# One fold of the statistics a unit instead of two in a group norm and 7x7 convolution kernel

**Trace summary.** One profiled execution on the slowest core, in us unless ns is written; L12 is line 12 of the kernel. 1 busy time (PEld: TensorE's weight loads), 2 busy tenths in 40 slices (PEclk: granted clock), 3 DMA queues, 4 the chain that ended last, 5 costly groups with the idle time before them and its releaser, 6 DMA issues.

```text
span 308.8 us, 9928 instructions
## 1 busy us (share of the span) xinstructions
PE 291.3 (94%) x3527; PEld 198.9 (64%) x3527; DVE 259.9 (84%) x426; ACT 208.0 (67%) x328; POOL 142.8 (46%) x256
## 2 busy tenths in 40 slices
PE   6955997999999999999999999999999999999991
PEld 3733675666666666666666666666666666666681
DVE  4599688989899898989898989989898989897241
ACT  3687676869687695959686968769595968470300
POOL 6134628273645455372828364545546282825000
PEclk9897999999999999999999999999999999999997
DMA  8968735699999999999999999999999986769605
GB/s 143 152 128 201 174 91 139 155 217 210 232 207 229 242 207 229 213 233 221 211 216 226 221 216 214 210 223 236 224 209 232 204 196 164 174 164 232 150 2 107
DMA packets 128383, 59.10 MB, mean 191 GB/s; under 512 B 122196, under 2 KB 122196, under 8 KB 128356
## 3 DMA queue, kind: packets, MB, share of 16 engines
q1 hardware_dynamic: 115268, 24.90, 45.1%
q0 software_dynamic: 9312, 33.04, 41.2%
q10 hardware_dynamic: 3776, 0.80, 1.4%
HBM read 12.88 MB, written 12.85 MB: 83 GB/s over the span
## 4 chain that ended last, share of the span: by engine, by line
PE 89%; DVE 3%; DMA 2%; POOL 2%; issue 2%; ACT 0%; DVEq 0%; POOLq 0%; ACTq 0%
PE ps_eo L898 29%; PE ps_x L898 21%; PE ps_s L898 21%; PE ps_y L898 14%; DMA xb<-xs 1%; DMA wnat<-L_conv_weight 1%; PE ps_eo L862 1%; POOL xb L782 1%; DVE xs L532 1%; PE ps_x L862 1%; DVE e L489 1%; PE ps_stat L828 1%; POOL xn L794 1%; PE ps_x L845 1%; DVE sums L681 0%
## 5 line engine op out<-in xcount | busy, mean ns | idle before, releaser
L782 POOL DMA_DIRECT2D xb<-xs x192 | 93.7, 494 | 132.1 <-DVE xs L532 126.2
L898 PE MATMUL ps_eo<-xs,w 128*64 128x392 f16 (+2 forms) x576 | 98.2, 323 | 0.1
L898 PE MATMUL ps_eo<-xb,w 128*64 128x392 f16 (+2 forms) x576 | 98.0, 323 | 0.0
L898 PEld LDWEIGHTS ps_eo<-xs,w 128*64 128x64 f16 x576 | 61.6, 109 | 26.7 <-DVE part L536 0.4
L898 PE MATMUL ps_s<-xb,w 128*64 128x392 f16 (+2 forms) x396 | 70.6, 328 | 3.2 <-DMA xb<-xs 3.2
L898 PE MATMUL ps_s<-xs,w 128*64 128x392 f16 (+2 forms) x396 | 70.7, 328 | 1.8 <-ACT m L378 1.8
L898 PE MATMUL ps_x<-xb,w 128*64 128x392 f16 (+1 forms) x402 | 69.2, 324 | 0.0
L898 PE MATMUL ps_x<-xs,w 128*64 128x392 f16 (+1 forms) x402 | 69.1, 324 | 0.0
L898 PEld LDWEIGHTS ps_eo<-xb,w 128*64 128x64 f16 x576 | 61.5, 109 | 1.8
L898 PEld LDWEIGHTS ps_s<-xs,w 128*64 128x64 f16 x396 | 43.2, 110 | 21.3 <-ACT m L378 2.2
L372 ACT ACTIVATE xs<-e 128x900 f16<-128x900 f32 x48 | 45.9, 956 | 13.2 <-DVE e L489 11.5
(11 more groups left out here) (100 smaller groups left out, 416.2 us busy)
## 6 DMA issues: line engine op xcount, KB each, us to landing
xb<-xs POOLq DMA_DIRECT2D x96, 168.8 KB, 3.8
xb<-xs POOLq DMA_DIRECT2D x96, 166.9 KB, 3.7
xraw<-x SPq DMA_DIRECT2D x124, 98.0 KB, 4.5
out<-result SPq DMA_DIRECT2D x120, 98.0 KB, 3.9
xraw<-x ACTq DMA_DIRECT2D x4, 98.0 KB, 4.1
out<-result SPq DMA_DIRECT2D x4, 56.0 KB, 2.3
out<-result ACTq DMA_DIRECT2D x4, 56.0 KB, 2.4
out<-result SPq DMA_DIRECT2D x4, 42.0 KB, 2.5
```

What stands on the lines that cost most here:

```text
L782: pool.dma_start(dst[32 * g:32 * g + 32, 0:run - line * past], src[32 * f:32 * f + 32, line * past:run]).then_inc(shifted[par][b], DMA)
L898: last = pe.matmul(into[p:p + HALF, :, 0:PER * wide], w[:, n // 2, s, q, t, :], moving.rearrange("p n q m -> p n (q m)"), start=fresh and ...
```

**Timings so far.**

| | before |
|---|---|
| median time of 3 runs (range) | 309.46 us (308.39 to 315.23) |
| time of the profiled execution | 310.6 us |
| its span | 308.8 us |
| mean granted TensorE clock | 0.982 |
| PE (TensorE) busy | 291.3 us, 94% of the span |
| DVE (VectorE) busy | 259.9 us, 84% |
| ACT (ScalarE) busy | 208.0 us, 67% |
| POOL (GpSimd) busy | 142.8 us, 46% |
| PE's share of the chain that ended last | 89% |

**Computes.**

```python
def construct_kernel(weight, P):
    Hk, Wk = DILATED_KS                      # (7, 7)
    ...
    for di, dj, frac in corners:
        kern = kern.at[:, cidx, ih + di, iw + dj].add(weight * frac[None], mode='drop')
    return kern

def _gn(v, G=32, eps=1e-05):
    ...
    m = jnp.mean(g, axis=(2, 3, 4), keepdims=True)
    s = jnp.var(g, axis=(2, 3, 4), keepdims=True)
    return ((g - m) / jnp.sqrt(s + eps)).reshape(v.shape)

x = x + _L0_conv_ref(_gn(x), L0_conv_weight, L0_conv_P, L0_conv_bias)   # padding 3, bias added
```

**Modification.** The variance fold of unit u+2 and the mean fold of unit u+3 become one matmul group over all four columns of `moments`, ahead of stream 5. ScalarE takes the sums of unit u+3 between the squares of unit u+2 and the second seed of unit u, with one `high` copy ahead of them. VectorE makes the negated mean of unit u+3 behind the variance of unit u+2. Units 0 to 3 keep a fold of the mean of their own; in unit 1 the fold of the mean of unit 3 and the joined fold (variance of unit 3, mean of unit 4) both stand.

```diff
--- before.py
+++ after.py
@@ -37,6 +37,7 @@
 OUTS = 7
 PARTS = ((0, 8), (8, ROWS))
 NEWTON = 4
+SEPARATE = 3
 DMA = 16
 LOAD = PER * GROUPS * DMA
 SHIFTS = GROUPS * DMA
@@ -191,10 +192,10 @@
             return LOAD * nth + (LOAD // PER if r == 0 else LOAD)
 
         def mean_fold(u):
-            return 2 * u + 1
+            return 2 * u + 1 if isinstance(u, int) and u <= SEPARATE else u + SEPARATE + 1
 
         def var_fold(u):
-            return 2 * u + 2
+            return 2 * u + 2 if isinstance(u, int) and u < SEPARATE else u + SEPARATE + 2
 
         def put(queue, u, par, m, g):
             queue.dma_start(dram_rows(out, u, m, g),
@@ -399,14 +400,18 @@
                 seed(u, h, 0, first)
                 if stats:
                     squares(u + 2, (h + 2) % RING)
+                if nxt:
+                    high(u + 1, a, *BATCHES[2], first=first)
+                if early:
+                    sums(u + 3, (h + 3) % RING, nth)
                 seed(u, h, 1, first)
                 if nxt:
-                    for batch in BATCHES[2:]:
-                        high(u + 1, a, *batch, first=first)
+                    high(u + 1, a, *BATCHES[3], first=first)
                 if stats:
                     root(u + 2)
-                if early:
-                    sums(u + 3, (h + 3) % RING, nth)
+                if nxt:
+                    high(u + 1, a, *BATCHES[4], first=first)
+                    high(u + 1, a, *BATCHES[5], first=first)
                 if stats:
                     normalise(u + 2, (h + 2) % RING)
 
@@ -582,14 +587,14 @@
                         add(two_phases(result[:, par, PLANE * m + SIDE * a:PLANE * m + SIDE * b], 1),
                             pair_of((ps_y, ps_x)[h])[:, line * a + m:line * b:PER], part[:, 1, line * a + m:line * b:PER])
 
-            def step(u, h, nth, nxt, stats):
+            def step(u, h, nth, nxt, stats, early):
                 a = 1 - h
                 if nxt:
                     odd_differences(u + 1, a)
                     differences(u + 1, a)
                 if not isinstance(u, int) or u:
                     outs_4(u - 1, a)
-                if stats:
+                if isinstance(u, int) and u == SEPARATE - 2:
                     mean(u + 2, h)
                 if nxt:
                     low(u + 1, a, *BATCHES[0])
@@ -602,6 +607,8 @@
                 outs_1(u)
                 if stats:
                     spread(u + 2)
+                if early:
+                    mean(u + 3, a)
                 if nxt:
                     low(u + 1, a, *BATCHES[3])
                 if stats:
@@ -731,13 +738,13 @@
             low(1, 1, *BATCHES[4])
             low(1, 1, *BATCHES[5])
             outs_3(0)
-            step(1, 1, 0, True, True)
+            step(1, 1, 0, True, True, True)
             with dve.Fori(1, UNITS // 2 - 2) as it:
                 for h in range(2):
-                    step(it * 2 + h, h, it, True, True)
+                    step(it * 2 + h, h, it, True, True, True)
             for h in range(4):
                 u = UNITS - 4 + h
-                step(u, u % 2, u // 2, u + 1 < UNITS, u + 2 < UNITS)
+                step(u, u % 2, u // 2, u + 1 < UNITS, u + 2 < UNITS, u + 3 < UNITS)
             last_outs(UNITS - 1, 1)
 
         @block.gpsimd
@@ -841,6 +848,13 @@
                 pe.wait_ge(var_ready, u)
                 fold_columns(0, PER)
 
+            def variance_and_next_mean(u):
+                pe.wait_ge(ssq_ready, u + 1)
+                pe.wait_ge(sum_ready, u + 2)
+                pe.wait_ge(var_ready, u)
+                pe.wait_ge(negmean_ready, u + 1)
+                fold_columns(0, 2 * PER)
+
             for n in range(5):
                 pe.matmul(ps_x[:, n % 2, 0:N], zeros[:, 0:128], zeros[:, 0:N], start=True, stop=True)
 
@@ -901,7 +915,7 @@
                                          skip_group_check=not fresh)
                 last.then_inc(conv_done, 1)
 
-            def step(u, par, nth, stats, first=False, last=False):
+            def step(u, par, nth, stats, early, first=False, last=False):
                 for s in range(NS):
                     if s == 0 and not first:
                         pe.wait_ge(combined, OUTS * (u - 1) + 2)
@@ -915,9 +929,11 @@
                         if s == 7:
                             variance(2)
                     elif stats:
-                        if s == 1:
+                        if s == 1 and isinstance(u, int) and u == SEPARATE - 2:
                             mean(u + 2)
-                        if s == 5:
+                        if s == 5 and early:
+                            variance_and_next_mean(u + 2)
+                        elif s == 5:
                             variance(u + 2)
                     if s == 4:
                         pe.wait_ge(seeded, 2 if first else 2 * u + 1)
@@ -937,13 +953,13 @@
                             convolve(u, par, s, nth, a, b, last_bank(s, h))
 
             for u in range(2):
-                step(u, u, 0, True, first=u == 0)
+                step(u, u, 0, True, True, first=u == 0)
             with pe.Fori(1, UNITS // 2 - 2) as it:
                 for h in range(2):
-                    step(it * 2 + h, h, it, True)
+                    step(it * 2 + h, h, it, True, True)
             for h in range(4):
                 u = UNITS - 4 + h
-                step(u, u % 2, u // 2, u + 2 < UNITS, last=u + 1 == UNITS)
+                step(u, u % 2, u // 2, u + 2 < UNITS, u + 3 < UNITS, last=u + 1 == UNITS)
 
 
 def kernel(**inputs):
```

**After the run.** The kernel now needs 2.2% more time.

The changed kernel took 316.87 us (median of 3 runs, 314.22 to 317.08) against 309.46 us. The ratio is 1.0225, with a 95% interval from 1.0187 to 1.0263: slower by 1.9 to 2.6%, so it is slower, and whether by more than 2% stays just open. The ratio compares fast runs only, since a kernel's time is now and then some per cent longer with the same code, as in the 315.23 us among the three runs before. The profiled execution has a span of 315.3 us at a mean granted clock of 0.992, so the TensorE clock is not what was lost.

A forecast was written before the change was run, and what follows sets the result against it. The prediction took TensorE to bound the kernel where the change acts. From 309.46 us it added one 1.7 us wait in unit 1 and took off 0.7 us for twelve folds, giving 310.4 us, range 308.6 to 312.0 us.

The forecast's parts named there:

- TensorE sets the end, and the other engines repeat their lists a little faster, waiting for each other and not for it: Where the change acts, TensorE was taken as the limit; VectorE, ScalarE and GpSimd were said not to wait for it.
- Twelve folds less save 0.7 us: On TensorE, units 4 to 15 lose their own mean fold: 12 folds of 0.06 us, 0.7 us saved.
- the wider fold costs the same: On TensorE, the variance fold that takes the mean's columns along should cost no more than the narrow one.
- One wait of about 1.7 us in unit 1: TensorE reaches the first joined fold at 58.19 us, its sums come at about 59.9: about 1.7 us lost, once.
- Sum of the two: Over the whole kernel, the 1.7 us wait added and the 0.7 us of folds removed: 310.4 us from 309.46.
- In unit 2 the sums are there at 76.0 us, 0.8 us ahead of TensorE, and no more waits are expected: At unit 2's joined fold, sums at 76.0 us precede TensorE at 76.8; the margin then grows, without further waits.
- Waits in every unit would give about 317 us: Joined folds wait in every unit for late sums or image: 12 waits of 0.6 us; slower by over 2%, chance 0.04.

**Why the prediction was wrong.**

The main cause of the measured 7.4 us (309.46 to 316.87 us) is an image that comes late. SyncE issues the load of a new image behind the store of an old one, in one list. With its place in the old list of ScalarE the image was there in time. The change asks for it over 4 us earlier: in unit 2 ScalarE came to the sums 6.2 us behind the start of the squares before (78.61 against 72.46 us) and 2.5 us behind it after (73.3 against 70.86 us), and the squares themselves no longer wait 0.62 us. With the load put ahead of the store, and nothing else, the changed kernel took 309.95 us where the kernel before took 309.60 us on that chip (ratio 0.9969 to 1.0033), and ScalarE's wait for images went from 15.3 us to 1.5 us. The kernel before with its loads put ahead of its stores took 309.42 us, so the order by itself gains nothing.

- *TensorE sets the end, and the other engines repeat their lists a little faster, waiting for each other and not for it.* Right for the kernel before, but with less room than the sentence suggests: ScalarE, VectorE and GpSimd wait for each other in a round of 16.69 us (GpSimd's normalising, 65.35 to 248.97 us in 11 units), only 0.2 us under TensorE's 16.92. A wait that lengthens that round by more can take the end over. And the last part left SyncE out: its store waits for results that hang on TensorE, and the next load waits behind the store.
- *Twelve folds less save 0.7 us.* The folds lie 16.83 us apart without waits, against 16.92 us before (75.11 to 261.19 us in 11 units): 0.09 us a unit, 1.1 us for 12, at a granted clock of 1.00 in both (and 16.92 us again in the kernel before with its loads put first). Mis-sized by 0.03 us each, and right in kind. That the wider fold costs the same is nearly so: the chain of waits has 0.06 us for the narrow one and 0.08 us for the wide one, so the chain's rows do not account for all of the 0.09 us.
- *One wait of about 1.7 us in unit 1.* Measured 1.92 us in the changed kernel, 1.91 us with the load ahead: right, and 0.2 us too small.
- *Sum of the two.* In the kernel before, the variance folds of units 1 and 13 lie 203.00 us apart (58.19 to 261.19). With the load ahead they lie 260.57 - (58.73 - 1.91) = 203.75 us apart, counted from where the first one began to wait. That is +0.75 us for the fold and its wait together, where the prediction said +1.0; the two terms that were priced hold.
- *In unit 2 the sums are there at 76.0 us, 0.8 us ahead of TensorE, and no more waits are expected.* This is the step that failed. It moved the sums forward in ScalarE's list and asked only when ScalarE would reach them (it did, at 73.3 us), not when their input would be there (75.4 us). The sums were done at 77.2 us, and the fold waited 1.68 us. The prediction's sum has no term for the load. With the load ahead the sums were done at 74.7 us, 0.8 us ahead of the fold at 75.48 us, so the margin was right for an image that is there. In the changed kernel the same two folds lie 269.19 - (59.03 - 1.92) = 212.08 us apart: 8.3 us more than with the load ahead, and the order of the load takes all of it away. Against the kernel before that is 9.1 us more, and the spans differ by 6.5 us only, since the stretch ahead of the fold of unit 1 was 1.1 us and that behind the fold of unit 13 was 1.5 us shorter in this trace. Neither looks like the change: 1.0 us of the first was there when VectorE began to write the filters (15.37 us after, 16.39 us before, with a mean granted clock of 1.00 and 0.83 between 8 and 16 us), and TensorE took 40.89 us from that last fold to its last matmul in both, so that all of the second lies in the last results and stores (5.2 and 6.7 us; 5.6 us in the kernel before with its loads put first).
- *Waits in every unit would give about 317 us.* This was named as the way to a slower end, with late sums or a late image as its reason, and given a chance of 0.04. The reason was right and underrated. That the time came out there is partly luck, since the count is another: not 12 waits of 0.6 us but 7 of 0.9 to 1.7 us behind that of unit 1.

Why not every unit waits: a late image delays the rest of its own unit, the next unit's list begins later by that much, and so the following image, which was sent for on the old beat, comes in time or nearly. In the later units the distances of the folds alternate, 16.74, 17.95, 16.74, 18.36 us. The lateness comes back two units on: in the chain of waits the fold that waited, at 113.12 us, makes VectorE's result late (124.75 us), the store waits for the result (125.56 us), the load stands behind the store (133.54 us), and ScalarE waits for that image at 145.75 us, just ahead of the fold at 147.78 us that waits again. This is read from the trace; no run varied the lateness by itself to show it.

The join as such is not needed for lateness to be dear. With two folds a unit again, and the early sums and the late load kept, the kernel still took 315.37 us against 309.60: by its chain of waits the delay reaches TensorE through the lists of ScalarE, VectorE and GpSimd as well. Whether the join adds to it is not shown, as the intervals of the two kernels overlap (1.9 to 2.6% and 0.9 to 2.4%).

What stays open: the wait in unit 1, which costs more (1.9 us) than the twelve folds save (1.1 us), was not taken away in a kernel whose images come in time, so what the change could be worth at best was not measured.

**What to carry to other kernels.**

When an operation moves forward in an engine's list, ask for each of its inputs when it arrives, the ones from memory first, and follow a load back to its place in the issuing engine's list; a buffer that is free does not mean that its load has been issued. Where a load stands behind a store that waits for results, a delay of the results comes back as a late load. An engine that is only just faster than the limiting one (16.7 against 16.9 us a unit here) has no room for a new wait, whether or not the limiting engine itself waits for it. And where one fold is made to wait for two inputs, price the first unit by itself: there TensorE has no lag to hide the wait in.

**What the runs showed of the hardware.**

In the five traces the eight DMAs of a load, 98 KB each, took 5.4 to 8.0 us of SyncE's list and the eight of a store 7.3 to 9.5 us. One DMA instruction took 0.61 us (load) and 0.65 us (store) in the median; short register instructions and gaps stand between them. In the first unit of the changed kernel's loop a store and a load took 14.9 us together, of a unit of about 17 us, and the order of the two alone was worth 2% (316.87 against 309.95 us).

The Trainium skill, DMA: Bandwidth & Descriptors, Issuing engines are not separate DMA queues, says that starting DMAs from several engines saves only the time on the sequencer, "which is usually small relative to the DMA itself". For one DMA the trace agrees in part: 0.61 us of issue beside 4.5 us from issue to landing in the median of the changed kernel's loads. For a list of eight it does not: the eight issues ahead of a load took 8.3 us, more than the load's own 4.5 us.

A fold of four small matmuls cost TensorE 0.06 us in the chain of waits with two columns each and 0.08 us with four; leaving one out of two took 0.09 us off the distance of units. Behind a wait, here in unit 1 of the changed kernel, the chain of waits puts it at 0.28 us:

```profile
57.49 1.56 issue
59.06 0.28 PE ps_stat L835 x4
```
